# Last stage of a fused kernel: products, copies and maxima put in another order inside a slot

**Profile.** How to read it: one execution, slowest core, us unless ns; L and a number is a source line. 1 busy time by engine, 2 the same in 40 slices (tenths; PEclk the granted TensorE clock), 3 DMA queues, 4 the chain that set the end, 5 groups by cost and what they waited for, 6 DMA issues and landing times.

```text
span 995.2 us, 40131 instructions
## 1 busy us (share of the span) xinstructions
PE 854.6 (86%) x16658; PEld 699.5 (70%) x16658; DVE 709.6 (71%) x2153; ACT 626.1 (63%) x1283; POOL 72.9 (7%) x87
## 2 busy tenths in 40 slices
PE   6999679999999999999998994948856788888885
PEld 3443669999999999999997764934644465555553
DVE  2345557777777777777776448765879999999994
ACT  2554546666666666666665462118876788888886
POOL 0000000000000000000000000483000111111110
PEclk9999979999999999999999997969979999999998
DMA  9500000000000000000000041003000000000000
GB/s 330 195 1 0 3 2 4 4 1 0 0 0 0 0 0 0 0 0 0 0 2 3 3 169 33 2 0 127 1 1 1 2 23 21 11 21 21 21 22 33
DMA packets 10498, 26.32 MB, mean 26 GB/s; under 512 B 1088, under 2 KB 7488, under 8 KB 9280
## 3 DMA queue, kind: packets, MB, share of 16 engines
q1 hardware_dynamic: 10432, 25.38, 7.0%
HBM read 21.18 MB, written 4.19 MB: 25 GB/s over the span
## 4 chain that ended last, share of the span: by engine, by line
PE 37%; DVE 24%; ACT 15%; issue 10%; POOL 2%; DVEq 1%; DMA 1%; ACTq 1%; SPq 0%
PE bank L618 18%; PE bank L662 7%; ACT area_x L1703 2%; PE bank L1654 2%; ACT area_s L1694 2%; PE bank L1096 2%; DVE h L809 2%; DVE shi L812 2%; POOL h L1362 2%; ACT area_s L700 2%; PE bank L1155 2%; ACT tc L707 2%; PE bank L1017 1%; ACT area_x L1688 1%; DVE area_x L1772 1%
## 5 line engine op out<-in xcount | busy, mean ns | idle before, releaser
L618 PE MATMUL bank<-shi,area_h 128*128 128x64 f16 x4096 | 198.5, 194 | 8.0 <-DVE shi L812 7.9
L618 PE MATMUL bank<-area_x,area_w 128*128 (+1 forms) x6144 | 201.3, 193 | 4.1 <-issue 3.1
L618 PEld LDWEIGHTS bank<-shi,area_h 128*128 128x128 f16 x4096 | 188.3, 99 | 10.0 <-DVE shi L812 8.7
L618 PEld LDWEIGHTS bank<-area_x,area_w 128*128 128x128 f16 x6144 | 190.4, 98 | 6.3 <-issue 5.8
L700 ACT ACTIVATE area_s<-bank,tiny 128x256 f32<-128x256 f32 x256 | 107.2, 469 | 116.7 <-PE bank L618 115.5
L618 PE MATMUL bank<-slo,area_h 128*128 128x64 f16 x2048 | 137.9, 194 | 0.0
L618 PEld LDWEIGHTS bank<-slo,area_h 128*128 128x128 f16 x2048 | 125.8, 98 | 0.0
L662 PE MATMUL bank<-area_x,area_w 128*128 128x256 f16 x576 | 73.7, 279 | 20.7 <-DVE area_x L837 18.4
L794 DVE SCALAR_TENSOR_TENSOR area_s<-area_s 128x128 f32<-128x128 f32 x128 | 36.8, 288 | 63.7 <-ACT area_s L700 63.6
L809 DVE SCALAR_TENSOR_TENSOR h<-area_s,tc 128x128 f32 (+1 forms) x128 | 37.3, 292 | 59.2 <-ACT tc L707 59.2
L662 PEld LDWEIGHTS bank<-area_x,area_w 128*128 128x128 f16 x576 | 53.5, 100 | 30.7 <-DVE area_x L837 20.4
(11 more groups left out here) (262 smaller groups left out, 1696.3 us busy)
## 6 DMA issues: line engine op xcount, KB each, us to landing
h<-in_xt SPq DMA_DIRECT2D x8, 512.0 KB, 12.6
out_xt<-res SPq DMA_DIRECT2D x16, 256.0 KB, 2.5
area_w<-in_wqkv SPq DMA_DIRECT2D x1, 3072.0 KB, 10.1
area_x<-in_low SPq DMA_DIRECT2D x8, 256.0 KB, 11.9
h<-in_wh SPq DMA_DIRECT2D x2, 1024.0 KB, 14.6
h<-in_wx SPq DMA_DIRECT2D x2, 1024.0 KB, 15.6
area_s<-in_wsm SPq DMA_DIRECT2D x2, 768.0 KB, 8.3
area_h<-in_wo SPq DMA_DIRECT2D x1, 1024.0 KB, 11.2
```

Of the source, the lines that this page charges most:

```text
L618: mm = pe.matmul(gbank(l, s)[:, b * N:(b + 1) * N], w[:, k, b * P:(b + 1) * P], src(k), start=False, skip_group_check=True, stop=(last and ...
```

**Starting point.**

- time, median of 3 runs: 996.76 us (995.34 to 997.05)
- the profiled execution: its time / its span: 997.0 us / 995.2 us
- TensorE busy: 854.6 us (86%)
- VectorE busy: 709.6 us (71%)
- ScalarE busy: 626.1 us (63%)
- GpSimd busy: 72.9 us (7%)
- mean granted TensorE clock: 0.962

**Reference program.**

```python
def step(h, z_t):                                   # 64 steps, one after the other
    gate = sigmoid(h @ Wh.T + z_t @ Wz.T + b)
    h_new = tanh(h * (1 - alpha) + gate * z_t)
    return h_new, h_new
# then on every row of hs, with weights quantised to -1, 0, 1 times a scale:
def act_quant(x):                                   # rows to 8-bit integers by their own maximum
    scale = 127.0 / clip(max(abs(x)), 1e-5)
    return clip(round(x * scale), -128, 127) / scale
gate, up = silu(act_quant(h) @ Wg.T), act_quant(h) @ Wu.T       # 256 -> 1024
x = x + act_quant(gate * up) @ Wd.T                             # 1024 -> 256
```

**Patch.** TensorE: the input product of the next even step (`zw_product(2 * i + 2, 0)`) goes ahead of the odd `step`; the turning of a state tile (F1) goes behind those of F2 and A; the first half of `gate_up` goes from before the odd `step` to behind it. ScalarE: the second `silu` goes up to just behind the even `gate`; both `aqt_copy` go ahead of the odd `gate`, and the first `scaled` behind it. VectorE: `mixz` is cut in two functions that are still called together, the even pair now ahead of the first `gated`; the one-column operations are dealt out among the large ones. No operation is added or dropped, and `largest` stays the last of a slot.

```diff
--- before.py
+++ after.py
@@ -1607,19 +1607,12 @@
                 par = i % 2 if par is None else par
                 st = tiles(i)
                 live = st["S"] is not None
+                f, c, a_, d = st["F1"], st["F2"], st["A"], st["F3"]
                 if live:
                     step(2 * i, 0)
                     zw_product(2 * i + 1, 1)
                 for g in listed(TURN, i, 0):
                     turned(pe, g)
-                f, c, a_, d = st["F1"], st["F2"], st["A"], st["F3"]
-                if f is not None:
-                    if c is not None:
-                        pe.wait_ge(sg("xq"), c + 1)
-                    pe.wait_ge(sg("h3"), 2 * f + 2)
-                    for k in range(KB):
-                        mm = pe.transpose(bank[2][:, k * P:(k + 1) * P], h3[1 - par][:, k], ident)
-                    mm.then_inc(sg("f1_t"), 1)
                 if c is not None:
                     if live:
                         pe.wait_ge(sg("tg3"), 2 * i + 1)
@@ -1637,15 +1630,24 @@
                     for b in range(IB):
                         mm = pe.transpose(bankh[3][:, b * P:(b + 1) * P], low_half(aq[1 - par][:, b * P:(b + 1) * P]), identb[:])
                     mm.then_inc(sg("f3_t"), 1)
+                if f is not None:
+                    if c is not None:
+                        pe.wait_ge(sg("xq"), c + 1)
+                    pe.wait_ge(sg("h3"), 2 * f + 2)
+                    for k in range(KB):
+                        mm = pe.transpose(bank[2][:, k * P:(k + 1) * P], h3[1 - par][:, k], ident)
+                    mm.then_inc(sg("f1_t"), 1)
+                if st["Z"] is not None:
+                    if c is not None:
+                        pe.wait_ge(sg("xqt"), c + 1)
+                    zw_product(2 * i + 2, 0)
+                if live:
+                    step(2 * i + 1, 1)
+                for g in listed(TURN, i, 1):
+                    turned(pe, g)
                 if c is not None:
                     pe.wait_ge(sg("xqt"), c + 1)
                     gate_up(c, 0)
-                if live:
-                    step(2 * i + 1, 1)
-                if st["Z"] is not None:
-                    zw_product(2 * i + 2, 0)
-                for g in listed(TURN, i, 1):
-                    turned(pe, g)
                 if d is not None:
                     if live:
                         pe.wait_ge(sg("tg3"), 2 * i + 2)
@@ -1721,6 +1723,8 @@
                 splits = listed(SPLIT, i, 0)
                 for g in splits[:1]:
                     z_high(act, g)
+                if u is not None:
+                    silu(u, 1 - par, 1)
                 if c is not None:
                     act.wait_ge(sg("f2_t"), c + 1)
                     act.activation(xqt.rearrange("p k m -> p (k m)"), bankh[0][:, 2 * P:4 * P], ACT.Identity,
@@ -1731,19 +1735,16 @@
                     z_high(act, g)
                 for g in listed(NORM, i, 0):
                     normed(act, g)
-                if u is not None:
-                    silu(u, 1 - par, 1)
-                if q is not None:
-                    scaled(q, par, 0)
                 if a_ is not None:
                     aqt_copy(a_, 1 - par, 0)
+                    aqt_copy(a_, 1 - par, 1)
                 if live:
                     gate(2 * i + 1, 1)
                 splits = listed(SPLIT, i, 1)
                 for g in splits[:1]:
                     z_high(act, g)
-                if a_ is not None:
-                    aqt_copy(a_, 1 - par, 1)
+                if q is not None:
+                    scaled(q, par, 0)
                 if live:
                     state(2 * i + 1, par, 1)
                 for g in splits[1:]:
@@ -1760,13 +1761,15 @@
             l3_slots(act, slot)
 
         def l3_dve(dve):
-            def mixz(t):
+            def mix_gate(t):
 
                 if isinstance(t, int):
                     dve.wait_ge(sg("x3_done"), KB * groups_upto(t))
                 dve.wait_ge(sg("tg3"), t + 1)
                 dve.scalar_tensor_tensor(gz, tg3, 1.0, res[:, :, bass.ds(t * N, N)], ALU.add, ALU.mult)\
                    .then_inc(sg("pre4"), 1)
+
+            def mix_leak(t):
                 dve.wait_ge(sg("pre4"), 2 * t + 1)
                 dve.wait_ge(sg("hl"), t + 1)
                 dve.scalar_tensor_tensor(pre4, gz, 0.5, hl, ALU.mult, ALU.add).then_inc(sg("pre4"), 1)
@@ -1798,25 +1801,22 @@
                 st = tiles(i)
                 live = st["S"] is not None
                 c, q, f, u = st["X4"], st["Q"], st["F1"], st["U"]
+                if q is not None:
+                    dve.wait_ge(sg("q_own"), 3 * q + 1)
+                    dve.tensor_scalar(qv, qmax, col(kap, q), EPS_Q, ALU.mult, ALU.max).then_inc(sg("q_own"), 1)
                 if c is not None:
                     dve.wait_ge(sg("f4_t"), c + 1)
                     r_ = res[:, :, bass.ds(c * P, P)]
                     dve.tensor_tensor(r_, bank[3][:, 0:D].rearrange("p (k x) -> p k x", k=KB), r_, ALU.add)\
                        .then_inc(sg("x4"), 1)
-                if u is not None:
-                    gated(u, 1 - par, 0)
-                if q is not None:
-                    dve.wait_ge(sg("q_own"), 3 * q + 1)
-                    dve.tensor_scalar(qv, qmax, col(kap, q), EPS_Q, ALU.mult, ALU.max).then_inc(sg("q_own"), 1)
-                if live:
-                    mixz(2 * i)
                 if q is not None:
                     dve.wait_ge(sg("q_own"), 3 * q + 2)
                     dve.reciprocal(qr, qv).then_inc(sg("q_own"), 1)
-                    dve.tensor_scalar(col(ko, q), qv, winvo, None, ALU.mult).then_inc(sg("ko"), 1)
-                    dve.wait_ge(sg("q_own"), 3 * q + 3)
-                    dve.tensor_scalar(usc[:, par:par + 1], qr, col(kap, q), 127.0, ALU.mult, ALU.mult)\
-                       .then_inc(sg("qs"), 1)
+                if live:
+                    mix_gate(2 * i)
+                    mix_leak(2 * i)
+                if u is not None:
+                    gated(u, 1 - par, 0)
                 if live:
                     split(2 * i, par, 0)
                 for g in listed(TURN, i, 0):
@@ -1827,21 +1827,29 @@
                     dve.wait_ge(sg("f1_t"), f + 1)
                     dve.tensor_reduce(kmax, bank[2][:, 0:D], AX, ALU.max, apply_absolute_value=True)\
                        .then_inc(sg("f1_own"), 1)
+                if q is not None:
+                    dve.wait_ge(sg("q_own"), 3 * q + 3)
+                    dve.tensor_scalar(usc[:, par:par + 1], qr, col(kap, q), 127.0, ALU.mult, ALU.mult)\
+                       .then_inc(sg("qs"), 1)
+                if f is not None:
+                    dve.wait_ge(sg("f1_own"), 3 * f + 1)
+                    dve.tensor_scalar(ks, kmax, EPS_Q, 1.0 / 127.0, ALU.max, ALU.mult).then_inc(sg("f1_own"), 1)
                 if u is not None:
                     gated(u, 1 - par, 1)
                 if f is not None:
-                    dve.wait_ge(sg("f1_own"), 3 * f + 1)
-                    dve.tensor_scalar(ks, kmax, EPS_Q, 1.0 / 127.0, ALU.max, ALU.mult).then_inc(sg("f1_own"), 1)
-                if f is not None:
+                    dve.wait_ge(sg("f1_own"), 3 * f + 2)
+                    dve.tensor_scalar(gsc[:, 1 - par:2 - par], winv[:, 0:1], ks, None, ALU.mult)
+                    dve.tensor_scalar(col(kap, f), winv[:, 1:2], ks, None, ALU.mult)
                     dve.wait_ge(sg("f1_own"), 3 * f + 2)
                     dve.reciprocal(kr, ks).then_inc(sg("f1_own"), 1)
-                    dve.tensor_scalar(gsc[:, 1 - par:2 - par], winv[:, 0:1], ks, None, ALU.mult)
-                    dve.tensor_scalar(col(kap, f), winv[:, 1:2], ks, None, ALU.mult)
                 if live:
-                    mixz(2 * i + 1)
+                    mix_gate(2 * i + 1)
+                    mix_leak(2 * i + 1)
                 if f is not None:
                     dve.wait_ge(sg("f1_own"), 3 * f + 3)
                     dve.tensor_scalar(xq[1 - par], bank[2][:, 0:D], kr, ROUND, ALU.mult, ALU.add).then_inc(sg("xq"), 1)
+                if q is not None:
+                    dve.tensor_scalar(col(ko, q), qv, winvo, None, ALU.mult).then_inc(sg("ko"), 1)
                 if live:
                     split(2 * i + 1, par, 1)
                 for g in listed(TURN, i, 1):
```

**Outcome.** Run time went down by 1.1%.

| | before | after |
|---|---|---|
| time, median of 4 runs | 996.32 us | 985.10 us (983.58 to 987.35) |
| ratio, 95% interval | | 0.9890 (0.9867 to 0.9913) |
| the profiled execution: its time / its span | 997.0 / 995.2 us | 984.24 / 982.4 us |
| one slot, mean of slots 8 to 29 | 7.02 us | 6.62 us |

What follows compares the result with a forecast made beforehand. The prediction took a round of waits through three engines to set the slot, with VectorE's 6.5 us as floor; 8.8 us from 22 slots plus 2 us from ten gave 996.8 - 10.8 = 986 us, likeliest 986.5, range 981 to 993.5.

Steps and rivals of the forecast that it cites:

- a round through three engines: Settled slots: VectorE, ScalarE and TensorE make each other wait by their orders, though ScalarE and TensorE have about 1 us slack.
- The forecast slot: Settled part of the stage: one slot was to fall from 7.07 us to about 6.65 us.
- the floor of 6.5 us: VectorE in a settled slot: its busy time, 46.10 of 50 us or 6.5 us a slot, stays as the new floor.
- the 0.4 us: VectorE in a settled slot: 0.4 of its 0.55 us idle time goes, the rest stays as gaps between dependent operations.
- 8.8 us: Gain over the 22 slots without extra input work, at 0.4 us a slot.
- two hold-ups: Even mix behind a 0.69 us gating product; odd gate behind silu, scaling and copy, starting odd mix 0.24 us late.
- the 2 us from the early slots: Ten slots before the 22: VectorE idles about 0.35 us a slot, of which 0.2 us was to go.
- the end of the stage: The drain, which the prediction left as it is, with no gain counted.
- The other side: Half gate_up before down product, odd state behind first scaling: 0.2 us a slot longer gives 1003 us; slower 0.11.

**Why the prediction was right, and where it was off.**

**The main cause.** The kernel took 985.10 us against 996.32 us (ratio 0.9890, interval 0.9867 to 0.9913) because ScalarE's new order shortened ScalarE's part of the round of waits that set a slot (two steps of the recurrence and the feed-forward pieces beside them). Put alone into the kernel before, it gave 982.23 us, and a slot in the stage's loop of 6.55 us, against 7.02 before and 6.62 with the whole change. Taken alone out of the changed kernel, it left 1009.95 us; that is more than before the change, because ScalarE's first scaling then also waits up to 0.7 us for a scale that VectorE's new order makes later. Within ScalarE's order, moving one silu (0.68 us long) up into the wait between the even gate and the copy of the turned rows gave a slot of 6.63 us and 984.69 us by itself. Before, ScalarE sat idle there for 0.38 us in each slot, and the silu stood further down, between the even state and the odd gate. The odd gate came 3.66 us behind the even one before, and 3.09 us after.

**Right: the slot was a round through three engines, and VectorE's work was the floor below it.** With 0.53 us of VectorE's work taken away, the kernel before kept its slot of 7.02 us, while the changed one fell from 6.62 to 6.15 us. The forecast slot was 6.65 us.

**Off: the floor of 6.5 us and what makes up the 0.4 us.** The prediction took VectorE's busy time of a slot, 6.5 us, as fixed, and let 0.4 of its 0.55 us of idle time go. The idle time fell by 0.17 us only (0.55 to 0.38). The other 0.23 us came off the busy time (6.47 to 6.24 us), though the 22 operations and the sum of their durations stayed: they overlap further. That the two come to the 0.4 us forecast is luck. A busy share read from a trace is therefore no fixed amount of work.

**Right in the sum for the settled slots, wrong in the credit.** 0.4 us times 22 slots was to give 8.8 us; the 21 slot lengths between the first and the last looped slot gave 8.5 us. But the prediction named two hold-ups as taken out: the even mix behind the gating product, and the late odd gate. In the loop only the second was worth anything. With VectorE's old order, in which the even mix stands behind the gating product, the other two engines' changes gave 984.20 us and a slot of 6.56 us. So in the loop the new VectorE order costs about 0.06 us a slot: its first one-column operation reads the row maximum right behind it and waits 0.15 us, where the old order had the output addition and a gating product in between. Outside the loop it gains. Two slots behind the loop (30 and 31, written out one by one) take 6.28 us each in the changed kernel, 6.51 us with VectorE's order put back, and 6.51 us with ScalarE's new order alone:

```profile
941.14 1.21 DVE L1786 TENSOR_REDUCE small<-area_x 128x1 f32<-128x1024 f32 x1
...
947.65 1.21 DVE L1786 TENSOR_REDUCE small<-area_x 128x1 f32<-128x1024 f32 x1
...
954.16 1.21 DVE L1786 TENSOR_REDUCE small<-area_x 128x1 f32<-128x1024 f32 x1
```

(row maxima with ScalarE's new order alone; with the whole change they start at 942.47, 948.75 and 955.03).

**Wrong: the 2 us from the early slots.** The prediction took 0.2 us from each of ten slots ahead of the loop; nothing came. From the stage's first gate to the row maximum of slot 7, the last ahead of the loop, it took 60.3 us before (737.3 to 797.6) and 60.2 us after (736.7 to 796.9). There are only eight slots ahead of the loop; the other two live ones lie behind it. The extra pieces of the stage's input, said above to lie in slots 0 to 10, lie in slots 0 to 5, as their tables count half slots. VectorE was busy 23.12 of 24 us from 768 to 792 us before, and its work did weigh there: with the row maximum halved, the stretch from the first gate on took 58.8 us (737.6 to 796.4). In the profile after, the granted clock from 768 to 792 us was 0.86 where it had been 1.00, which may hide a gain. With a clock of 1.00 there it was small too: with ScalarE's new order alone, the stretch from the first gate on took 60.1 us (736.9 to 797.0), and with the silu's move alone 60.5 us (735.1 to 795.6).

**Missing: the end of the stage.** The prediction left it as it was, and the profile shows 3.6 us less behind the row maximum of slot 28, the last but one of the loop. Of that 2.0 us lie before the last odd gate (18.8 us before, 945.0 to 963.8; 16.8 us after, 935.8 to 952.6): three more live slots, and an odd gate that comes earlier in its slot. With ScalarE's order alone 1.6 of these 2.0 us came (17.2 us, 934.6 to 951.8). The other 1.6 us of the 3.6 lie behind the last odd gate, and most of it is the clock. The last pieces of the chain before ran at a granted clock of 0.68 (985 to 990 us) and then 0.50, that is 1.2 GHz; in the 5 us ahead, at a clock of 1.00, TensorE had been busy for 2.29 us:

```profile
988.01 0.69 PE bank L1666 x2
988.70 1.72 PE bank L1654 x8
...
990.97 0.70 PE bank L1666 x2
```

and after, at 1.00:

```profile
976.57 0.44 PE bank L1668 x2
977.01 0.89 PE bank L1656 x8
...
978.45 0.45 PE bank L1668 x2
```

The same three pieces of TensorE took 3.11 us against 1.78 us, a difference of 1.3 us. The old order alone does not bring the low clock to these pieces: with the row maximum halved and nothing else changed, the kernel before had 1.00 in its last 5 us. Why the clock fell where it did in each run stays open. The missing 2 us at the start and the unforeseen 2.0 us before the last odd gate cancel, and that is luck; it is a part of why the total, 11.2 us between the medians against 10.8 us forecast, came so close.

**The other side.** The prediction feared that half of the gate-and-up product ahead of the down product would lengthen the round, and that the odd state would wait behind the first scaling. Neither came. Beside ScalarE's new order, TensorE's changed the slot from 6.55 to 6.56 us only, and in the changed kernel the odd state waited 0.57 us for VectorE's mix, not for the scaling. With TensorE's old order alone put back the kernel was slower, 989.86 us and 6.78 us a slot, because that half product had to wait up to 0.6 us for the gating product that VectorE now does later. TensorE's and VectorE's changes belong together. Added to ScalarE's they lose 1.3 us in the loop and win 0.4 us behind it, up to the last odd gate, and by the medians the kernel with ScalarE's order alone was the faster (982.23 against 985.10 us).

The Trainium skill, "Perfetto Trace Analysis", section "Identifying the Most-Contended Engine", says to optimise the engine of highest occupancy first. Here that would have been VectorE, at 46.10 of 50 us, and in the loop it holds only for the changed kernel: taking 0.53 us from it bought nothing before and 0.47 us after. The same page, section "Optimization Strategy", says to look in the gaps of that engine for the semaphore it waits for; with this the traces agree, since the wait of VectorE's odd mix for the odd gate led to ScalarE's order.

**What to carry to other kernels.**

Where every engine has a fixed order and a semaphore round goes through three of them, an engine 92% busy need not be the limit. Look in the round for an engine that idles right behind the start of its turn, and give it a piece that is ready and that otherwise stands before its next hand-over: one such move gave nearly all of the gain here. To see whether the fullest engine is the limit, shrink one of its operations, and see whether the slot moves. When several engines are reordered at once, try each order alone; here TensorE's new order mostly paid for what VectorE's had broken. Measure looped and written-out slots apart: the same VectorE order lost 0.06 us a slot in the loop and won 0.23 us outside it.

**What the runs showed of the hardware.**

The 0.15 us behind the row maximum are for the most part no price of the dependence itself. In the written-out slots the same one-column operation, reading the same maximum, starts 0.04 us behind its end (950.00 us, behind 948.75 + 1.21). In the loop it starts 0.15 us behind (871.15 us, behind 869.78 + 1.21), and a register operation of 0.06 us, which comes with the loop, stands in the gap:

```profile
869.78 1.22 DVE small L1790
...
871.03 0.06 DVEq L1806
...
871.15 0.07 DVE small L1806
```

In the old order the first register operation of a slot ran while the maximum was still running: at 945.8 us in slot 29, while the maximum of slot 28 lasts from 945.01 to 946.22 us. There the output addition behind the maximum, which doesn't read it, starts 0.08 us ahead of the maximum's end:

```profile
874.74 1.21 DVE L1787 TENSOR_REDUCE small<-area_x 128x1 f32<-128x1024 f32 x1
...
875.87 0.41 DVE L1804 TENSOR_TENSOR res<-bank,res 128x256 f32 x1
```

So the dependence alone costs about 0.12 us here (0.04 behind the end instead of 0.08 ahead), and the loop's register operation behind the wait about 0.11 us more. Other pairs agree: the second operation of the mix, which reads the first, starts 0.03 us behind its end (877.45 us, behind 877.14 + 0.28). The Trainium skill, "VectorE: DVE Perf Modes", section "The DRAIN you can't avoid", tells of eight copies that took the same time with a semaphore after each as with one at the end, and says that the semaphore costs nothing extra there; here, where the next operation waits on it, the overlap is lost and it does cost.

The row maximum over 1024 columns took 1212 ns and over 512 columns 679 ns, so 533 ns of it go with 512 columns and, if the time grows evenly with the columns, about 146 ns are fixed.
